# Four-layer conditioned transformer on eight cores: modulation products in column groups, layer-0 biases as products

### What is the reference?

```python
# layer 0: linear attention; q and k by softmax over features / over tokens
q = (LN(x) @ Wq + bq); k = (LN(x) @ Wk + bk); v = (LN(x) @ Wv + bv)
ctx = einsum('bnhd,bnhl->bhdl', softmax_tokens(k), v)
y = einsum('bnhd,bhdl->bnhl', softmax_features(q), ctx)
scale, shift = split(silu(cond) @ emb_W + emb_b)
x = x + cond * (silu(LN(y) * (1 + scale) + shift) @ out_W + out_b)
# layers 1 and 2: six modulation vectors a layer, 16 heads of 16, MLP of 1024
shift1, scale1, gate1, shift2, scale2, gate2 = split(silu(cond) @ Wc + bc, 6)
x = x + gate1 * (attention(LN(x) * (1 + scale1) + shift1) @ Wo + bo)
x = x + gate2 * (gelu((LN(x) * (1 + scale2) + shift2) @ W1 + b1) @ W2 + b2)
# layer 3: the same shape with RMS norm, products of int8-rounded activations by ternary weights
xn = x * rsqrt(mean(x * x) + 1e-6) * g * (1 + scale) + shift
```

### What does the change do?

Modulation of layers 1 and 2: the 1536 columns are cut into four groups (half of the layer by half of the features, 384 columns each), and each group goes to 32 columns of the array, so its result lies on partitions 32g to 32g+7 (`silu_t` is padded with zeros from 8 to 32 columns). One step takes the place of four, and what VectorE and GpSimd do after it is on 128 partitions by 128 columns a vector. The vectors go through a DRAM tensor of 128 rows, and each load of them is two. Layer 0: the biases of q and v are added by depth-1 products ahead of the dense ones; the copy of v moves from VectorE to ScalarE. Loads of the start are issued by two engines. Layer 3's mean square is one pass with an accumulator in place of mean, variance and their sum. The orders of all five engines and the table `SPARE` (237 products before, 223 after) are other ones.

```diff
-                            c = [slice(0, 2 * D), slice(2 * D, 3 * D), slice(3 * D, 5 * D), slice(5 * D, 6 * D)][i]
-                            ins = dense(own(o, l)[:, 0:c.stop - c.start], [silu_t[:, k, :] for k in range(KT)], [w_mod[l][:, k, c] for k in range(KT)])
+                                w = w_mod[l].rearrange("p k (h v c d) -> p k h c v d", h=2, c=2, d=CHUNK)
+                                for k in range(KT):
+                                    for g in range(GROUPS):
+                                        ins = nc.tensor.matmul(o[GROUP * g:GROUP * g + GROUP, 0:3 * CHUNK], silu_t[:, k, :], w[:, k, g // 2, g % 2, :, :], start=(k == 0), stop=(k == KT - 1))
...
-                        if l < 3 and i % 2 == 0:
-                            r = rows_l[:, h, 0:2, :]
-                            at = 0 if l == 0 else 3 * h
-                            nc.vector.scalar_tensor_tensor(out=r[:, 0, :], in0=o[:, 0:D], scalar=1.0, in1=v[:, at, :], op0=ALU.add, op1=ALU.add)
-                            ins = nc.vector.tensor_tensor(r[:, 1, :], o[:, D:2 * D], v[:, at + 1, :], ALU.add)
...
-                            ins = nc.vector.tensor_tensor(rows_l[:, h, 2, :], o[:, 0:D], v[:, 3 * h + 2, :], ALU.add)
+                            o = b[:, 0:3 * CHUNK].rearrange("p (v d) -> p v d", d=CHUNK)
+                            nc.vector.scalar_tensor_tensor(out=rows_g[l][:, 0, :], in0=o[:, 0, :], scalar=1.0, in1=params_g[l][:, 0, :], op0=ALU.add, op1=ALU.add)
+                            ins = nc.vector.tensor_tensor(rows_g[l][:, 1:3, :], o[:, 1:3, :], params_g[l][:, 1:3, :], ALU.add)
...
+                        pool.dma_start(mods_g[l], flat(r[:, :, :])).then_inc(mods_stored[l], 16)
...
+                    if l in (1, 2):
+                        for c in range(2):
+                            r = GROUP * (2 * h + c) + GB * s
+                            src = mods_g[l][r:r + GB].unsqueeze(0).to_broadcast([TL, GB, 4 * CHUNK])
+                            sp.dma_start(flat(mod[s][h][:, :, :])[:, c * 4 * CHUNK:(c + 1) * 4 * CHUNK], src).then_inc(mod_loaded[h][s], 16)
...
                         if l == 0:
+                            pe.wait_ge(rows0_loaded, 32)
+                            for t in range(TT):
+                                nc.tensor.matmul(o[:, t * D:(t + 1) * D], ones[0:1, :], bq0_row if stage == "Q" else bv0_row, start=(t == 0), stop=False, skip_group_check=True)
...
-                        drain(nc.vector.tensor_tensor(q0[s], tiles(bank(s, l, stage)[:, :]), bq0_rows.unsqueeze(1).to_broadcast([P, PAIRS, D]), ALU.add), s, l, stage)
-                        a = q0[s].rearrange("p t (h d) -> p (t h) d", d=HD)
-                        link(nc.vector.tensor_reduce(mx, a, AX.X, ALU.max))
-                        nc.vector.tensor_tensor(a, a, mx.unsqueeze(2).to_broadcast([P, PAIRS * HEADS, HD]), ALU.subtract).then_inc(exp0_in[s], 1)
+                        link(nc.vector.tensor_reduce(mx, o, AX.X, ALU.max))
+                        drain(nc.vector.tensor_tensor(q0[s].rearrange("p t (h d) -> p (t h) d", d=HD), o, mx.unsqueeze(2).to_broadcast([P, PAIRS * HEADS, HD]), ALU.subtract), s, l, stage)
...
-                        drain(nc.vector.tensor_tensor(v0_tok[s], tiles(bank(s, l, stage)[:, :]), bv_rows[l].unsqueeze(1).to_broadcast([P, PAIRS, D]), ALU.add), s, l, stage)
+                        drain(nc.scalar.copy(v0_tok[s], tiles(o)), s, l, stage)
...
+                            for t in range(TT):
+                                ins = nc.vector.scalar_tensor_tensor(out=tmp[s][:, t * D:(t + 1) * D], in0=src[:, t, :], scalar=1.0, in1=src[:, t, :],
+                                                                     op0=ALU.mult, op1=ALU.mult, accum_out=mean_sq[s][:, t:t + 1])
+                            link(ins)
+                            nc.vector.tensor_scalar(var_eps[s][:, :], mean_sq[s][:, :], 1.0 / D, RMS_EPS, ALU.mult, ALU.add).then_inc(stats_ready[s], 1)
...
+                act.dma_start(norm_row, d["norm0"].unsqueeze(0)).then_inc(norm_loaded, 16)
+                act.dma_start(cond_rows[:, :], d["cond"]).then_inc(cond_loaded, 16)
+                act.dma_start(xs[1][:, :, :], d["x"][1]).then_inc(x_loaded[1], 16)
+                act.dma_start(flat(cond_t[:, :, :]), d["cond_t"]).then_inc(cond_loaded, 16)
+                for c in (ROW_COLS["bq0"], ROW_COLS["bv"]):
+                    act.dma_start(rows[0:1, c:c + D], d["rows_att"][c:c + D].unsqueeze(0)).then_inc(rows0_loaded, 16)
```

More of the change, by code:

```diff
@@ L43 @@
 PREP = STREAMS
-QUARTER = {0: 0, 1: 32, 2: 64, 3: 0}
+GROUPS, GROUP = 4, 32
+CHUNK = D // 2
 BANKS = ("D", "Y", "S", "T")
@@ L89, in prep_steps @@
     steps = [(0, "NORM", 0), (0, "CQ", 0), (0, "E", 0), (0, "STORE", 0), (0, "ROWS", 0), (1, "LOAD", 0)]
-    steps += [(1, "E", c) for c in range(4)] + [(1, "ROWS", 0), (1, "LOAD", 1), (1, "LOAD", 2)]
-    steps += [(2, "LOAD", 3)] + [(2, "E", c) for c in range(4)] + [(2, "LOAD", 0), (2, "LOAD", 1), (2, "LOAD", 2)]
+    steps += [(1, "E", 0), (1, "ROWS", 0), (1, "LOAD", 1), (1, "LOAD", 2)]
+    steps += [(2, "LOAD", 3), (2, "E", 0), (2, "LOAD", 0), (2, "LOAD", 1), (2, "LOAD", 2)]
     steps += [(3, "RAW", 0), (3, "RAW", 1)]
@@ L113 @@
[L113 to L115 removed]
+    "PE": ("1020020002112010220011002011111100221020101111010000101010010102001000211010211112002110102221010210222020010112120002"
+           "2001200121001201000100001101101010011011011212110101200010110111001001001011000000111101111000111010001011111111101001"
+           "10011010011011110000111"),
@@ new lines @@
+    "ACT": ("2000112101002200200001120011100101211120210111220220220011100120000120010010101101011011011020011122002200100012210001"
+            "1200110202000000000020211111110110111111101001102101101211102000001100011011120000011010111101000010011101111111100100"
+            "11110100011111000101011"),
+    "DVE": ("0002211021000021001001001222001011112111110002021100101012000001100100102122011102210112122122211000000001222000022020"
+            "1101000010011111010001100100111121211211111101111101101000000000220000000111110100011101110001011100001111111110101001"
+            "10110001101100001110111"),
@@ new lines @@
+    "POOL": ("0020110122100000000111112112102021010011022100112002212001222122222222122111100000000000000000011110000111111111000200"
+             "0222221211100001111111100000011111100000001111101111111111100000000000000001111111110000000000011111110000000000011110"
+             "01001101111111111111111"),
+    "SP": ("0121022222202222021212211111100000000000000000002011211000112221112111211101002011020000111200202000211020111210111102"
+           "1111102000100012000001111010011101100011111111111111111111001000000110111111010001110001000100001111111001111111000000"
+           "00000000001100100000111"),
@@ L226, in build @@
         bv_rows = {l: rows[:, ROW_COLS["bv"] + l * D:ROW_COLS["bv"] + (l + 1) * D] for l in range(LAYERS)}
-        bq0_rows = rows[:, ROW_COLS["bq0"]:ROW_COLS["bq0"] + D]
+        bq0_row, bv0_row = (rows[0:1, c:c + D] for c in (ROW_COLS["bq0"], ROW_COLS["bv"]))
         bfc1_rows = w_att[1][:, 0:2, :, :].rearrange("p n k d -> p (n k d)")
@@ L248, in build @@
         ada_step = sb("ada_step", [BATCH, 2])
-        params = sb("params", [P, max(PARAM_VECS), D])
+        params = sb("params", [P, max(PARAM_VECS[0], PARAM_VECS[3]), D])
         norm_row = params[96:97, 0:2, :].rearrange("p a d -> p (a d)")
-        mod_rows = sb("mod_rows", [P, 2, 4, D])
-        shift_part = sb("shift_part", [P, 2, D])
+        mod_rows = sb("mod_rows", [BATCH, 2, 4, D])
+        shift_part = sb("shift_part", [BATCH, D])
+        params_g = {l: sb(f"params_g{l}", [P, {1: 4, 2: 6}[l], CHUNK]) for l in (1, 2)}
+        rows_g = {l: sb(f"rows_g{l}", [P, 4, CHUNK]) for l in (1, 2)}
+        shift_part_g = sb("shift_part_g", [P, CHUNK])
         xs = [sb(f"xs{s}", [P, TT, D]) for s in R]
@@ L304, in build @@
             [sem(f"{n}{s}") for s in R] for n in ("x_stored", "stats_ready", "rstd_ready", "xm_ready", "probs_ready", "bias_added", "dequantised"))
-        x_updated, exp0_in, exp0_out, silu_in, yq_ready, gelu_out, hq_ready = (
-            [sem(f"{n}{s}") for s in R] for n in ("x_updated", "exp0_in", "exp0_out", "silu_in", "yq_ready", "gelu_out", "hq_ready"))
+        x_updated, exp0_out, silu_in, yq_ready, gelu_out, hq_ready = (
+            [sem(f"{n}{s}") for s in R] for n in ("x_updated", "exp0_out", "silu_in", "yq_ready", "gelu_out", "hq_ready"))
         queries_ready, even_keys_ready, odd_keys_ready, values_ready, first_read, x_scaled = (
@@ L366, in flat, with chunks, chunked, vector @@
             return ap.rearrange("p a b -> p (a b)")
+        def chunks(ap, l):
+            return ap.rearrange("p (c d) -> p c d", c=2) if l in (1, 2) else ap
+        def chunked(ap, l):
+            return ap.rearrange("p t (c d) -> p t c d", c=2) if l in (1, 2) else ap
+        def vector(s, l, h, n):
+            if l in (1, 2):
```

(101 more changed lines are left out.)

72 lines of the change are left out of this document (22 added, 50 removed), and 18 rows, old and new, of the table SPARE.

### What did one profiled run look like?

How to read it: one execution, slowest core, us unless ns; L and a number is a source line. 1 busy time by engine, 2 the same in 40 slices (tenths; PEclk the granted TensorE clock), 3 DMA queues, 4 the chain that set the end, 5 groups by cost and what they waited for, 6 DMA issues and landing times.

```text
span 263.0 us, 4917 instructions; the slowest of 8 cores (260.6 to 263.0 us)
## 1 busy us (share of the span) xinstructions
PE 232.1 (88%) x1913; PEld 177.6 (68%) x1913; DVE 179.8 (68%) x405; ACT 125.4 (48%) x210; POOL 56.2 (21%) x60
## 2 busy tenths in 40 slices
PE   5889996869999999999996989998999979786863
PEld 2648555647867578887775868777888768564552
DVE  4579884956568823291579495468858969599991
ACT  2143020203856243234985389345459775633551
POOL 6142042323000290330003040125401210233000
PEclk9999996898999999999999999999999999999999
DMA  5966449589995063800001607014000700000011
GB/s 94 294 243 81 66 103 185 147 229 325 303 312 161 1 198 143 237 5 0 0 2 21 221 1 242 2 42 129 0 2 2 161 2 0 2 0 1 2 40 40
DMA packets 7624, 26.56 MB, mean 101 GB/s; under 512 B 1257, under 2 KB 2161, under 8 KB 6266
## 3 DMA queue, kind: packets, MB, share of 16 engines
q1 hardware_dynamic: 7506, 26.06, 36.1%
q0 software_dynamic: 96, 0.20, 0.3%
HBM read 25.47 MB, written 0.79 MB: 100 GB/s over the span
## 4 chain that ended last, share of the span: by engine, by line
PE 43%; issue 17%; DVE 16%; ACT 11%; DMA 7%; POOL 3%; ACTq 0%; SPq 0%; DVEq 0%; POOLq 0%
PE bankY L480 11%; PE bankS L659 8%; PE bankD L480 8%; DMA mods<-mod_rows 3%; PE bankT L480 3%; PE bankY L630 3%; ACT region L720 2%; DMA mod<-mods 2%; PE bankT L620 2%; DVE xm L947 2%; DVE q_max L955 2%; PE bankS L611 1%; ACT probs L793 1%; ACT probs_t L801 1%; POOL rstd L910 1%
## 5 line engine op out<-in xcount | busy, mean ns | idle before, releaser
L910 POOL TENSOR_TENSOR rstd<-var_eps,minus_half 128x2 f32<-128x2 f32 x16 | 13.1, 820 | 110.0 <-DVE var_eps L1047 108.8
L659 PE MATMUL bankS<-w,k_heads 128*128 128x256 f32 x128 | 30.2, 382 | 0.0
L659 PEld LDWEIGHTS bankS<-w,k_heads 128*128 128x128 f32 x128 | 23.7, 190 | 3.5 <-issue 0.5
L918 POOL TENSOR_TENSOR xs<-xs,mod 128x512 f32<-128x512 f32 x14 | 19.6, 1401 | 26.9 <-DVE xm L959 14.8
L486 PE MATMUL bankY<-ones 128*128 128x256 bf16 x120 | 19.0, 284 | 4.0 <-DVE k_heads L1204 1.5
L801 ACT COPY probs_t<-bankT 128x512 f32<-128x512 f32 x24 | 14.0, 584 | 11.0 <-PE bankT L620 10.8
L486 PEld LDWEIGHTS bankY<-ones 128*128 128x128 bf16 x120 | 11.6, 102 | 9.5 <-DVE k_heads L1204 2.5
L793 ACT ACTIVATE probs<-probs 128x512 f32<-128x512 f32 x24 | 14.6, 627 | 6.1 <-DVE probs L1168 6.0
L1165 DVE TENSOR_REDUCE peak<-bankS 128x8 f32<-128x512 f32 x12 | 8.3, 690 | 12.8 <-PE bankS L611 12.8
L480 PE MATMUL bankD<-w_att,x_t 128*128 128x256 f32 x64 | 15.9, 391 | 0.5 <-ACT x_t L736 0.5
L630 PEld LDWEIGHTS bankY<-v_heads,probs_t 128*64 128x64 f32 x384 | 13.1, 137 | 4.7 <-issue 4.0
(11 more groups left out here) (202 smaller groups left out, 511.6 us busy)
## 6 DMA issues: line engine op xcount, KB each, us to landing
mod<-mods SPq DMA_DIRECT2D x12, 512.0 KB, 7.3
w<-in_w SPq DMA_DIRECT2D x4, 1024.0 KB, 18.8
region<-in_raw SPq DMA_DIRECT2D x4, 1024.0 KB, 7.2
region<-in_w_mod SPq DMA_DIRECT2D x2, 1536.0 KB, 15.2
w_att<-in_w_att SPq DMA_DIRECT2D x6, 256.0 KB, 9.4
w_att<-in_w_att SPq DMA_DIRECT2D x2, 768.0 KB, 16.0
w<-mods SPq DMA_DIRECT2D x8, 128.0 KB, 10.4
xs<-in_x SPq DMA_DIRECT2D x2, 256.0 KB, 4.8
```

The source lines that it names most:

```text
L659: ins = nc.tensor.matmul(banks[s, "S"][:, t * D:(t + 1) * D], hid[s][:, i % 2, j * GT + t * P:j * GT + (t + 1) * P], w2[l][:, f, :], start ...
L910: signal(nc.gpsimd.tensor_tensor(rstd[s][:, :], var_eps[s][:, :], minus_half[:, :], ALU.pow), rstd_ready[s], n)
L918: signal(nc.gpsimd.tensor_tensor(xs[s][:, :, :], xs[s][:, :, :], mod[s][h][:, 3:4, :].to_broadcast([P, TT, D]), ALU.add), bias_added[s], b ...
```

### How long did it take before?

| | before |
|---|---|
| time, median of 2 runs | 264.61 us (264.38 to 264.83) |
| the profiled execution's own time | 264.77 us |
| its span, slowest of 8 cores | 263.0 us (others 260.6 to 262.4) |
| PE busy | 232.1 us, 88% |
| DVE busy | 179.8 us, 68% |
| ACT busy | 125.4 us, 48% |
| POOL busy | 56.2 us, 21% |

### What was predicted before the run?

The prediction took TensorE to bound the kernel where the change acts. Net 6.4 us of TensorE, 1.5 us of VectorE work and waits and 1 us of earlier loads summed to -8.9 us, or 255.7; it predicted 256 us, 251 to 261.5.

### What happened to the run time?

Run time went down by 0.77%.

| | before | after |
|---|---|---|
| time, median (21 and 22 runs) | 264.34 us | 263.21 us |
| ratio after to before, 95% interval | | 0.9923 (0.9892 to 0.9955) |
| profiled execution: own time, span of the slowest core | 264.77, 263.0 us | 260.43, 258.6 us |
| spans of the eight cores | 260.6 to 263.0 us | 249.1 to 258.6 us |
| granted clock, mean of a core | 0.980 to 0.987 | 0.967 to 1.000 |

The kernel is 0.8% faster, 2 us, where 8.6 us were forecast. The predicted 256 us and its range of 251 to 261.5 us both miss. (In some executions the cores of one half of the chip, 0 to 3 or 4 to 7, run longer at a lower clock; the medians hold all executions, the ratio and the figures for fastest, mean and slowest core near the end only those without that.)

A forecast was written before the change was run, and what follows sets the result against it.

The forecast's parts named there:

- TensorE bounds the stretch with the modulation products, so time saved there is time saved: Layer 1's modulation products: TensorE busy 12.98 of 13 us, on the last-ending chain; net 6.4 us saved, nearly all there.
- Column groups run side by side: 11.1 us of products become 2.8: Modulation products of layers 1 and 2: four column groups come near four times the rate, saving 8.3 us of TensorE.
- The bias products cost 8 records, 1.9 us: Layer 0's depth-1 bias products: 8 records of 256 columns at 0.24 us give back 1.9 us of TensorE's saving.
- The single-pass mean square shortens four waits: Layer 3: four waits shorter by some tenths of a us each, counted within 1.5 us with VectorE's savings.
- VectorE's shorter modulation work and the earlier first loads are worth 2.5 us: VectorE's ten fewer 0.42 us operations, four fewer bias additions and layer 3's shorter waits: 1.5 us; earlier first loads: 1 us.
- The new orders may take or give 2 us: Orders of the engines: an allowance of 2 us more either way around the summed 255.7 us.
- all my terms together: Whole kernel: net 6.4 us of TensorE, 1.5 us of VectorE and waits, 1 us of first loads; sum -8.9 us.
- The strongest way to a slower kernel is new gaps with the clock falling in them, and groups that run one after another: Order gaps, clock falls and serial column groups together cost 5 us over before: 270 us; chance of slower 0.04.
- I leave the loss of clock between 39 and 52 us as it is: After TensorE's waits in the context stage: clock at 0.74, a loss of some 3 to 5 us, assumed unchanged.

### Why was the prediction wrong?

**The outcome.** Forecast were 256 us, 8.6 us less than before; measured was a median of 263.21 us against 264.34, by the ratio 2 us less. The change is worth 11.5 to 14 us on a core that is not disturbed (249.1 us against 260.6 to 263.0) and 2 us in the time, which is that of the slowest of eight cores. The rest is held back by waits of VectorE and TensorE that differ from core to core, and by falls of TensorE's clock, on whichever core has most of them. On one chip, medians over the executions that the ratio counts, of fastest core, mean and slowest core: before 260.4, 261.9 and 263.4 us; after 251.3, 258.1 and 262.8 us; with two orders set back 250.6, 254.6 and 258.9 us. The change moved the fastest core by 9 us, the mean by 4 and the slowest by 0.6.

**The main cause.** Layer 0's modulation vectors are stored to DRAM and loaded back, and were in use at 36.3 to 38.3 us in the old kernel, with a wait of at most 0.6 us; they had landed 0 to 2.3 us ahead of that use. What the change saved up to there ran into that load on six of eight cores: on one of the two slowest VectorE waited 4.9 us, TensorE behind it 4.2 us, and the clock was 0.64 in the next 4 us. The six came to the first update of `x`, which ends layer 0, 4.2 to 9.3 us after the fastest core, which did not wait, and ended 7.1 to 9.5 us after it. With the load taken away, no core waited or lost clock there (that update at 43.8 to 46.1 us on seven of eight cores, against 47.6 to 52.7 us on the six that waited); the same taken away in the old kernel changed neither half of the chip by more than 0.5 us. The change itself made it worse: eight loads of 12 KB in place of one of 96 KB stand in the queue ahead of these loads, 3.7 us of issuing, which put 3.7 to 7.0 us between the store of the vectors and their first load in place of 2.5 to 3.0. With the eight moved behind, it was 2.5 us again and the wait at most 0.8 us. How soon a load lands differs too: of two cores that issued the same loads at the same times, one had the last of them at 31.2 us and did not wait, the other at 37.2 us and waited 4.2.

**The second cause.** The new order puts TensorE's transposes of the rounded conditioning, which hang on the small loads of the start, ahead of a product that was ready. In the new kernel's own profile that is one core of eight: TensorE stood for 3.4 us and then ran at half clock for 8 us; with the small loads moved behind, on another chip, it was three cores, 2.8 to 3.9 us, and they ended last. With the old order set back one core waited 4.4 us for such a load, and its clock stayed at 1.00. Setting back this order of TensorE and the place of the small loads, both together, brought the ratio to the old kernel from 0.9955 (0.9919 to 0.9992) to 0.9814 (0.9761 to 0.9868) on one chip.

**What is left.** Even then the time was 260.9 us, not 256. The two slowest cores of that kernel lost their clock in layer 3 (0.50 in 208 to 212 us), and five of eight cores of the new kernel did so between 200 and 240 us, where the old kernel's clock stayed at 1.00. No run takes this loss away, so its cause is not shown.

Point by point:

- *TensorE bounds the stretch with the modulation products, so time saved there is time saved.* This step failed. TensorE was 12.98 of 13 us busy there, but spare products were part of that (19 in 26 to 39 us on core 0), and the path a few us on was decided by a load that did not move. A load that lands just in time shows no wait, and I did not look for one.
- *Column groups run side by side: 11.1 us of products become 2.8.* Right. The chain after shows one layer's 16 records:

```profile
80.66 1.43 PE bankT L546 x16
```

  Twice this is 2.9 us. In a row they would take an estimated 5.5 us a layer, at 0.45 us for a record of 512 columns, so four groups gave 3.8 times. The Trainium skill, "TensorE: Matmul & The Clock Gate", section "Why this matters for your kernels", states 2.38 times for three such groups of 512 columns; this trace goes the same way, further, with four of 384.
- *The bias products cost 8 records, 1.9 us.* Mis-sized by the count. The code has eight such products, and the trace shows two records for each, 16 in four groups of 1.06 us as here, 4.2 us in all:

```profile
14.14 1.06 PE bankD L611 x4
```

  So TensorE gained 4.0 us (11.1 - 2.9 - 4.2), not 6.4.
- *The single-pass mean square shortens four waits.* Wrong: it lengthened them. Mean, variance and their sum took 1.52 us from start to end before (182.50 to 184.02 us on core 0); two passes with the accumulator and the last step took 2.06 us (167.01 to 169.07). The first pass of a pair took 0.43 us, about what the same form without accumulator takes (0.48); the second, right behind it, took 1.50:

```profile
167.01 0.43 DVE L1096 SCALAR_TENSOR_TENSOR probs<-xs 128x256 f32<-128x256 f32 x1
167.36 0.08 DVE L1096 DVE_READ_ACCUMULATOR probs<-xs 128x1 f32 x1
167.36 1.50 DVE L1096 SCALAR_TENSOR_TENSOR probs<-xs 128x256 f32<-128x256 f32 x1
168.79 0.07 DVE L1096 DVE_READ_ACCUMULATOR probs<-xs 128x1 f32 x1
168.90 0.17 DVE L1099 TENSOR_SCALAR var_eps<-mean_sq 128x2 f32<-128x2 f32 x1
```

- *VectorE's shorter modulation work and the earlier first loads are worth 2.5 us.* Earlier they were, but not worth that: on six cores the store of layer 0's vectors began at 18.9 to 20.4 us, against 20.5 to 22.5 us before, and that gain ended at the load behind it. VectorE lost twelve of its 0.42 us operations, not ten, for four of 0.29 and 0.41 us; what that was worth in time no run separates.
- *The new orders may take or give 2 us.* Far too small. With the old orders the new operations took 272.9 us on a chip where the old kernel took 269.4. The 11.5 to 14 us of an undisturbed core, more than the 8.9 us of all my terms together, are orders and operations taken together: core 0 used the load 5.5 us earlier than in the old kernel, and its first update of `x` came 7.0 us earlier.
- *The strongest way to a slower kernel is new gaps with the clock falling in them, and groups that run one after another.* Half of it came: the groups ran side by side, but new falls of the clock appeared behind the wait for the transposes and in layer 3.
- *I leave the loss of clock between 39 and 52 us as it is.* On the core whose clock never fell (1.000, 249.1 us) it went away. On five of the six cores that waited for the load it stayed, 0.50 to 0.65 in the lowest stretch of 4 us before 48 us; in the old kernel it was 0.50 to 0.78 on all eight. I had the clock only as something the new orders might make worse, and treated the program as one core. The Trainium skill, "TensorE: Matmul & The Clock Gate", section "What's actually happening", says that the throttled level is the default and activity lifts it. The falls to 0.50 behind idle time here, and the return to 1.00 while TensorE is busy, agree; the start does not show it, as the first 4 us ran at 1.00.

What stays open: why the clock falls at 200 to 240 us on some cores only (just ahead of it TensorE waited 0.57 and 0.98 us on core 5, which fell, and 0.57 and 0.97 us on core 0, which did not), how much of the time the load alone costs (its removal was timed on another chip than the kernel after), and how the gain of an undisturbed core splits between operations and orders.

### What carries over to other kernels?

Before counting savings, list the transfers that are used within a microsecond or two of landing: they show no wait, and everything saved ahead of them ends there. With the time set by the slowest of eight cores, look at the spans of all: a change can move the fastest core by 9 us and the slowest by 0.6. Splitting one load into eight is paid on the queue that issues it, so keep what the next stage waits for in front; and in a list of in-order steps, one that hangs on a late small load belongs behind one that is ready.

### What did the runs show of the hardware?

- The size of a transfer did not set the time of its issue on SyncE: on core 5 a load of 12 KB took 0.42 us and one of 384 KB 0.41 us, so eight small ones cost 3.7 us of the queue. The Trainium skill, "DMA: Bandwidth & Descriptors", section "Issuing engines are not separate DMA queues", calls the time on the sequencer usually small against the transfer. For one transfer this trace agrees (median 0.59 us of issuing, 9.7 us to landing for the loads of layer 0's vectors on core 5); the eight in front of them added up to 3.7 us.
- The same program on eight cores drew different DMA times: at 28 to 32 us core 0 moved 211 GB/s with its DMA engines full, core 5 66 GB/s with them at 0.97. Cores 0 and 4 issued their first four loads of layer 0's vectors at the same times, 24.0 to 25.8 us; the last landed at 31.2 us on core 0 and at 37.2 us on core 4.
- Of two accumulating VectorE operations of 128x256 float32 in a row the first took 0.42 to 0.55 us and the second 1.48 to 1.50 us, in all four pairs on cores 0 and 5, each with 0.08 us to read the accumulator.
- A depth-1 product of 256 float32 columns is no cheaper than a full-depth one: 1.06 us for four records, where eight full-depth ones took 1.73 to 1.99 us.
- TensorE's clock also fell without idle time. On the two chips of the experiments it stood at 0.81, between its levels of 1.2 and 2.4 GHz, for 3 to 15 us at a time while TensorE was busy, mostly between 90 and 125 us, on two neighbouring cores at once (0 and 1, 2 and 3, 4 and 5, 6 and 7). The two kernels' own profiles, on the first chip, show none of this, which is one reason not to compare spans of different chips. Core 5 with both orders set back:

```profile
100.00:104.00 4.00, 4.00 (x19) 3.41 (x18) 2.79 (x5) 0.94 (x3) 2.87 (x2) 0.81 0.51 197
```
